# A decoder layer's last stage: division by pairs of tiles, a running count in four steps, a shorter inverse of the routing, shares of work for GpSimd; and a later place for the hats

## The chip, the cores and the metric

The kernel runs on one core of one Trainium2 chip, as one launch. The metric is the device time of an execution in microseconds (us). A profiled execution of the same program gives the trace: busy times, waits, granted TensorE clock and transfers.

## What is computed

One decoder layer over x (32 sequences of 56 tokens, 128 wide; 1792 tokens in all), all in float32:

```python
x = _layernorm(x + attn(x))                 # causal, 16 heads of 8, 4 key heads, cosine-normalised, rotary
x = _layernorm(x + xattn(x, ctx_1024))      # 1500 context rows a sequence
x = _layernorm(x + ffn(x))                  # 8 experts, 2 a token, 280 slots an expert
...
# the end of xattn
gate = sigmoid(attended @ Wgate.T + b_gate)
output = gate * attended + (1.0 - gate) * residual
...
# the routing of ffn
pos = cumsum(onehot, axis=0)[...] - 1; keep = pos < cap
buf = zeros((e, cap, d)).at[e_flat, posc].add(where(keep, xf[tok], 0))
out = gelu(buf @ w1 + b1) @ w2 + b2
y = sum over a token's kept choices of weight * out[e, pos], over the sum of the weights
```

## The kernel before

Three stages follow each other, each a block in which the five engines run their own programs and meet at the end: `self_attention`, `cross_attention`, `mix_and_experts`. Tokens lie as 16 tiles (NT) of 112 rows (TP).

**Cross attention** is a software pipeline over the 32 sequences: `period(i, p)` holds, for sequence p, twelve chunks of scores, exponentials and values, and for later sequences the loading of the context (p + 4, `next_context`), its statistics on VectorE (p + 4, line 1129), its normalisation on ScalarE (p + 3, line 202), its transposes on TensorE (p + 3, line 982), keys, rotation and the running maxima (p + 2 and p + 1, lines 995, 1121, 1019, 1114). Periods run from -4; the negative ones fill the pipeline. SP issues all transfers in the order of its program. It begins with eight loads of the `hats` (27 rows each of the score operand `stack`, line 874) and six of bias rows (line 879), and only then enters its periods: in period -2 the three pieces of context 2 (line 891), each after the transposes that free its half of `xin` (`xT_made`), and the split queries (line 897). The first score product (period 0) waits for the hats and bias rows.

**The last stage** is one long chain through the engines, with little beside it:

- Division (lines 1377, 1528, 1530): for each of 16 tiles TensorE transposes four blocks of the attention's sums into one of two PSUM banks; VectorE takes the reciprocals of 16 denominators and multiplies 128 columns. A bank is free again when the tile two before is done.
- `turn` and `product` (lines 1353, 1362) through Wout and Wgate. GpSimd subtracts `x1` from `gated` (line 1328). After the sigmoid VectorE multiplies all 16 tiles by the gate (line 1547), adds 2·x1 (line 1548), and normalises (lines 139 to 148) into x2. SP keeps x2 in DRAM as `tokens`.
- Routing: the expert counts before each token are two small products (lines 1399, 1400) plus a running sum over tiles, 15 additions of 8 columns one after another (line 1581). The slot numbers are turned into a block of 112 slots (compare with `edge`, count by a reduction, line 1597) and a place within it; the inverse, token by slot, is 32 bf16 products (line 1406) of one-hot rows (line 1606) with two halves, high and low, of the token's number (line 1602). Six small operations (lines 1610 to 1618, after a copy and with a second result) make `back`, where a slot's result goes (row of 2 x 1792), and `pick`, the token that it takes (row of 1792).
- GpSimd issues 20 indirect gathers (line 1334), 112 slots each, and later 20 indirect scatters (line 1342), two for each pair of turned result tiles. Expert products are lines 1426 and 1433; each pair of result tiles is turned (line 1460) after the expert that completes it, and copied by VectorE (line 1641). Slots 1568 to 1791 (pair 7) are complete after expert 6, but are turned behind the products of expert 7.
- Combination, in four groups of four tiles: ScalarE weighs the second choice (line 1506), VectorE the first and adds x2 (line 1666), then adds the two (line 1670), statistics (lines 1672 to 1677), reciprocal and shift (1657, 1658); ScalarE finishes (line 1500). ScalarE's order is: weighted 0, weighted 1, root 0, weighted 2, root 1, finish 0, weighted 3, root 2, finish 1, root 3, finish 2, finish 3.

`Own.link` waits for an operation's own end before the next of its engine; `mark` lets the next start.

## Time and profile before

| | us |
|---|---|
| median of three runs (1144.05, 1144.38, 1152.05) | 1144.38 |
| profiled execution, its own time | 1148.77 |
| span of its trace | 1147.0 |
| busy in the span: TensorE, VectorE, ScalarE, GpSimd | 971.0, 809.6, 760.3, 762.2 |

Span is the time from the first to the last instruction; 1.77 us of the profiled execution lie around it. Busy times are of the whole span; the stages have different limits, so they are read stage by stage. Self attention ends at about 118 us, the last stage begins at about 992 us. Of the forty slices of the span the TensorE clock is below nine tenths in some of the first six and of the last six only.

### The profile page before, as it was taken

The page shows a single profiled execution, that of the slowest core. Times are in us where ns is not written, and L with a number is a line of the kernel's source. Part 1 is how long each engine was busy: PE and PEld are TensorE (multiplying, and loading weights), DVE is VectorE, ACT ScalarE, POOL GpSimd, SP SyncE. Part 2 cuts the span into 40 slices and gives each one's busy share as a digit, 9 for nine tenths or more (in the row PEclk, how much of TensorE's full clock was granted, in tenths as well). Part 3 has the DMA queues.
Part 4 walks back from the last instruction along what each step waited for, and adds up shares of the span by engine and source line. Part 5 has one row for each costly group of instructions (what it writes and reads, how often), then busy time and mean ns, then how long its engine had stood idle before and what let it go on. Part 6 is the DMA issues. An engine that isn't in the chain of part 4 may idle for free. (4 is left out here: it accounts for less than half of the span.)

```text
span 1147.0 us, 32197 instructions
## 1 busy us (share of the span) xinstructions
PE 971.0 (85%) x11036; PEld 708.2 (62%) x11036; DVE 809.6 (71%) x1930; ACT 760.3 (66%) x1269; POOL 762.2 (66%) x674
## 2 busy tenths in 40 slices
PE   6985378999999999999999999999999998653680
PEld 4544146766777777766777777767777777443460
DVE  6554388888778888888778888888888863277224
ACT  5543237877787887887787887887788875321334
POOL 6632378878888877878888877878888863010660
PEclk9886589999999999999999999999999999885695
DMA  7101645666776667666666666666676566451114
GB/s 220 56 17 33 111 112 141 161 173 161 185 177 173 174 165 177 160 167 161 183 174 178 171 169 176 160 168 162 180 171 181 144 148 157 165 210 33 34 41 102
DMA packets 82856, 167.22 MB, mean 146 GB/s; under 512 B 25418, under 2 KB 46570, under 8 KB 82296
## 3 DMA queue, kind: packets, MB, share of 16 engines
q1 hardware_dynamic: 80952, 163.36, 55.2%
q0 software_dynamic: 1280, 2.30, 0.7%
q10 hardware_dynamic: 576, 0.92, 0.2%
q8 instruction: 30, 0.49, 0.2%
q14 instruction: 18, 0.15, 0.0%
HBM read 80.58 MB, written 11.86 MB: 81 GB/s over the span
## 5 line engine op out<-in xcount | busy, mean ns | idle before, releaser
L1114 DVE TENSOR_REDUCE b_mx<-psum 128x1 f32<-128x500 f32 x672 | 427.6, 671 | 119.6 <-PE psum L1019 113.3
L1074 ACT ACTIVATE b_prob<-psum 125x896 f32<-125x896 f32 x384 | 352.1, 918 | 111.4 <-PE psum L969 110.2
L1019 PE MATMUL psum<-b_khi,b_qmax 128*128 128x500 f32 x672 | 247.3, 421 | 38.2 <-DVE b_mx L1114 32.0
L969 PE MATMUL psum<-b_qstack,b_stack 123*125 123x224 f32 x1536 | 260.9, 293 | 4.1 <-DMA b_qstack<-bias_nodes 2.4
L969 PEld LDWEIGHTS psum<-b_qstack,b_stack 123*125 123x125 f32 x1536 | 199.5, 188 | 43.5 <-issue 33.2
L1181 POOL TENSOR_TENSOR b_kt<-b_kt,tab 128x500 f32<-128x500 f32 x96 | 120.4, 1254 | 120.9 <-DVE b_kt L1122 120.9
L952 PEld LDWEIGHTS psum<-b_prob,cross_vx 125*32 125x32 f32 x6144 | 140.6, 110 | 86.6 <-issue 79.9
L202 ACT ACTIVATE xin<-xin,ctx_shift,ctx_rstd 125x128 f32<-125x128 f32 x384 | 170.3, 488 | 28.2 <-POOL ctx_shift L194 28.2
L952 PE MATMUL psum<-b_prob,cross_vx 125*32 125x112 f32 x6144 | 187.6, 262 | 1.5 <-ACT b_o L1057 0.9
L1174 POOL TENSOR_TENSOR b_qstack<-b_qs,ct 96x896 fp32r<-96x896 f32 x96 | 159.7, 1678 | 0.0
L1019 PEld LDWEIGHTS psum<-b_khi,b_qmax 128*128 128x128 f32 x672 | 112.9, 193 | 74.2 <-DVE b_mx L1114 68.6
L1189 POOL TENSOR_TENSOR b_klo<-b_kt,b_khi 128x500 fp32r<-128x500 f32 x96 | 121.6, 1267 | 28.2 <-ACT b_khi L1065 28.0
L1184 POOL TENSOR_TENSOR b_kt<-b_kt 128x500 f32<-128x500 f32 x96 | 120.2, 1252 | 7.5
L995 PE MATMUL psum<-b_xT,wt 128*128 128x500 f32 x192 | 109.6, 653 | 7.6 <-ACT b_xT L1093 4.5
L1007 PEld LDWEIGHTS psum<-wt,b_xT 128*125 128x125 f32 x768 | 99.2, 189 | 8.7 <-DVE b_kt L1122 1.4
L1007 PE MATMUL psum<-wt,b_xT 128*125 128x128 f32 x768 | 100.3, 274 | 1.0 <-DVE b_kt L1122 1.0
L1129 DVE BATCH_NORM_STATS2 ctx_stats<-xin 125x6 f32<-125x128 f32 x372 | 87.8, 278 | 11.7 <-DMA xin<-ctx_in 6.0
L1121 DVE TENSOR_TENSOR b_kt<-psum,tab 128x500 f32<-128x500 f32 x96 | 64.7, 674 | 39.2 <-PE psum L995 39.2
L1093 ACT ACTIVATE b_xT<-psum,wt 128x500 f32<-128x500 f32 x96 | 73.6, 767 | 25.4 <-PE psum L982 25.4
L1083 ACT COPY cross_vx<-psum 125x512 f32<-125x512 f32 x96 | 56.8, 592 | 45.2 <-PE psum L1007 45.2
L194 POOL TENSOR_TENSOR ctx_rstd<-ctx_scaled,whole 125x12 f32<-125x12 f32 x32 | 72.9, 2279 | 2.5
L1122 DVE STREAM_SHUFFLE b_kt<-psum 128x500 f32<-128x500 f32 x96 | 69.1, 720 | 0.0
(201 smaller groups left out, 983.1 us busy)
## 6 DMA issues: line engine op xcount, KB each, us to landing
b_stack<-b_khi SPq DMA_DIRECT2D x256, 187.5 KB, 3.1
b_qstack<-bias_nodes SPq DMA_DIRECT2D x384, 91.0 KB
xin<-ctx_in SPq DMA_DIRECT2D x96, 256.0 KB, 3.6
b_stack<-b_klo SPq DMA_DIRECT2D x128, 187.5 KB, 3.5
c_w<-w SPq DMA_DIRECT2D x2, 2048.0 KB, 12.1
o_sums<-b_o SPq DMA_DIRECT2D x16, 224.0 KB, 3.1
c_o<-o_sums SPq DMA_DIRECT2D x4, 896.0 KB, 7.7
b_qs<-xq_split SPq DMA_DIRECT2D x96, 28.0 KB, 1.9
```

The lines of the kernel that those rows point to most:

```text
L202: act.activation(x, x, ACT.Identity, bias=at["shift"][:, c:c + 1], scale=at["rstd"][:, c:c + 1])\
L952: mm = pe.matmul(psum[32 * j:32 * j + 32, BV, half * OC:(half + 1) * OC], vx[:, n % 2, c, VH * VW * g:VH * VW * g + 32], prob[:, c % 4, OC ...
L969: mm = pe.matmul(psum[0:CH, 2 * (c % 2) + g // 2, GC * (g % 2):GC * (g % 2 + 1)], stack[0:97 + 2 * HAT, n % 2, g, c * CH:(c + 1) * CH], qs ...
L995: pe.matmul(psum[:, BX, 0:KB], W("xk"), xT[:, n % 2, r * KB:(r + 1) * KB], start=True, stop=True).then_inc(k_made, 1)
L1007: mm = pe.matmul(psum[0:CH, BX, c * D:(c + 1) * D], xT[:, n % 2, at:at + CH], W("xv"), start=True, stop=True)
L1019: pe.matmul(psum[:, BK + (seq(0, n) * NU + j) % 2, 0:KB], qmax[:, n % 2, :, :].rearrange("p h q -> p (h q)")[:, 128 * m:128 * (m + 1)], kh ...
L1074: act.activation(prob[:, c % 4, :].rearrange("p (a c) -> p a c", a=2), psum[0:CH, 2 * (c % 2):2 * (c % 2) + 2, 0:HALF], ACT.Exp).then_inc( ...
L1114: dve.tensor_reduce(mx[:, m, r:r + 1], psum[:, BK + (seq(0, n) * NU + j) % 2, 0:KB], AX.X, ALU.max)\
L1174: pool.tensor_tensor(qstack[0:96, n % 2, j, :, :].rearrange("p g (h q) -> p g h q", h=GH), strided(qs[:, n % 2, :, :], [[T, NG], [0, GH], ...
L1181: pool.tensor_tensor(t[:, 1, :], t[:, 1, :], tab[:, 1, r * KB:(r + 1) * KB], ALU.mult)\
L1184: pool.tensor_tensor(t[:, 0, :], t[:, 0, :], t[:, 1, :], ALU.add).then_inc(k_sum, 1)
L1189: pool.tensor_tensor(klo[:, n % 2, cols], kt[:, r, 0, :], khi[:, n % 2, cols].bitcast(F32), ALU.subtract).then_inc(k_split, 1)
```

## The change

Nine things change.

1. `first_rows`: SP issues the hats and the first bias rows at the start of period -1 instead of ahead of all periods.
2. Division takes two tiles at a time, in pairs of banks, with eight banks in turn; the columns come out in another order, and the rows of Wout are permuted on the host to match. TensorE waits for the last division before it turns `att`.
3. GpSimd, after its subtraction, doubles `x1` of the last four tiles, multiplies their `gated` by the gate and adds; VectorE does the same for the first twelve only, and waits for GpSimd before the statistics.
4. The running count is four additions of 128 columns with doubling distance (`run`), in zeros set before.
5. The block of a slot is a multiplication, then the addition and subtraction of a constant that rounds; no reduction.
6. GpSimd makes the high half of `parts`; TensorE's first product of the inverse waits for it.
7. Token numbers count down from 7168, so an empty slot falls out of bounds by itself; `tokens` holds x2 twice (eight DMAs instead of four), so gathers use `back` too and `pick` is gone.
8. Pair 7 is turned and copied ahead of expert 7's second product and its eviction.
9. In groups 1 to 3 of the combination GpSimd adds x2 to the weighted second choice, and VectorE's weighing of the first choice adds that; line 1670 remains for group 0.

```diff
@@ cross_attention, SP
-            for b in range(2):
-                for g in range(NG):
-                    sp.dma_start(stack[96:97 + 2 * HAT, b, g, :].bitcast(F32), hat_dram).then_inc(hat_put, 16)
...
+            def first_rows():
+                for b in range(2):
+                    for g in range(NG):
+                        sp.dma_start(stack[96:97 + 2 * HAT, b, g, :].bitcast(F32), hat_dram).then_inc(hat_put, 16)
+                for n in range(2):
+                    for c in range(QC):
+                        bias(n, c)
...
             def period(i, p):
+                if isinstance(i, int) and p == -1:
+                    first_rows()
@@ mix_and_experts, SP
-                sp.dma_start(token_rows[:, 4 * n:4 * n + 4, :], x2[:, 4 * n:4 * n + 4, :]).then_inc(kept, 16)
+                for c in range(TOPK):
+                    sp.dma_start(token_rows[:, c, 4 * n:4 * n + 4, :], x2[:, 4 * n:4 * n + 4, :]).then_inc(kept, 16)
@@ GpSimd
             pool.tensor_tensor(gated[:], gated[:], x1[:], ALU.subtract).then_inc(less_made, 1)
+            last = slice(NT - 4, NT)
+            pool.wait_ge(less_made, 1)
+            pool.tensor_tensor(x1[:, last, :], x1[:, last, :], x1[:, last, :], ALU.add).then_inc(less_made, 1)
+            pool.wait_ge(less_made, 2)
+            pool.wait_ge(sig_out, 1)
+            pool.tensor_tensor(gated[:, last, :], gated[:, last, :], x2[:, last, :], ALU.mult).then_inc(less_made, 1)
+            pool.wait_ge(less_made, 3)
+            pool.tensor_tensor(gated[:, last, :], gated[:, last, :], x1[:, last, :], ALU.add).then_inc(less_made, 1)
             pool.wait_ge(index_made, 1)
+            pool.tensor_tensor(parts[:, :, 0:NQ], inside, strided(C("high")[0:TP], [[1, TOPK * NT], [0, NQ]]),
+                               ALU.mult).then_inc(less_made, 1)
+            pool.wait_ge(index_made, 2)
...
+            for n in range(1, 4):
+                part = picked[:, 1, 4 * n:4 * n + 4, :]
+                pool.wait_ge(second_weighted, 4 * (n + 1))
+                pool.tensor_tensor(part, part, x2[:, 4 * n:4 * n + 4, :], ALU.add).then_inc(less_made, 1)
@@ TensorE
-                if t >= 2:
-                    pe.wait_ge(att_out, t - 1)
+                if t >= 8 and t % 2 == 0:
+                    pe.wait_ge(att_out, t - 6)
...
+            pe.wait_ge(att_out, NT)
             turn(pe, aT_made, att_out, att, TP, 4)
...
+                if q == 0:
+                    pe.wait_ge(less_made, 5)
...
-                if e >= 1:
+                if e >= 1 and e < E:
                     outcome(e - 1)
+                for whole in ((e - 1,) if e < E else (E - 1, E)):
+                    if whole == E:
+                        outcome(E - 1)
+                    if whole > 0:
+                        pe.wait_ge(z_out, whole)
...
@@ VectorE
-                own.link(dve.reciprocal(strided(rden[:, t % 2, :], [[4, 4], [1, 4]]),
-                                        strided(p, [[32, 4], [128, 4]], HD)))
+                p, over = psum[0:TP, 2 * (g % 4), :], rden[:, g % 2, :]
+                own.link(dve.reciprocal(strided(over, [[8, 4], [1, 8]]), strided(p, [[32, 4], [128, 8]], HD)))
...
+            most = slice(0, NT - 4)
+            own.link(dve.tensor_tensor(gated[:, most, :], gated[:, most, :], x2[:, most, :], ALU.mult))
...
+            dve.wait_ge(less_made, 4)
             layernorm_dve(own, TP, gated, x2, stats, mv, rstd, std_in, (std_out, 1), x2_made)
...
-            for t in range(1, NT):
-                own.link(dve.tensor_tensor(rt[:, 3, t, :], rt[:, 3, t - 1, :], rt[:, 4, t - 1, :], ALU.add))
+            for n in range(4):
+                of = run[:, n % 2]
+                own.link(dve.tensor_tensor(run[:, 1 - n % 2, 8:, :], of[:, 8:, :], of[:, 8 - 2 ** n:8 + NT - 2 ** n, :],
+                                           ALU.add))
...
-            own.mark(dve.tensor_reduce(block_of[:], reached[:, :, 1:NQ], AX.X, ALU.add))
+            own.link(dve.tensor_scalar(block_of[:], slot, 1.0 / TP, 0.5 - 0.5 / TP, ALU.mult, ALU.subtract))
+            own.link(dve.tensor_scalar(block_of[:], block_of[:], WHOLE, None, ALU.add))
+            own.link(dve.tensor_scalar(block_of[:], block_of[:], WHOLE, None, ALU.subtract))
...
+            dve.wait_ge(index_made, 1)
+            own.link(dve.tensor_tensor(parts[:, :, NQ:2 * NQ], inside, ..., ALU.mult))
...
-            own.link(dve.tensor_copy(back[:], found[:, 4, :]))
-            dve.tensor_copy(pick[:], found[:, 5, :]).then_inc(index_made, 1)
+            own.link(dve.tensor_scalar(found[:, 3, :], found[:, 2, :], -1.0, float(NOWHERE), ALU.mult, ALU.add))
+            dve.tensor_copy(back[:], found[:, 3, :]).then_inc(index_made, 1)
...
-                expert_out(e)
+                if e < E - 1:
+                    expert_out(e)
...
+            expert_out(E - 1)
...
+                if n >= 1:
+                    dve.wait_ge(less_made, 5 + n)
```

## Rows read from the trace of the kernel before

**Rows 1.** Timeline of SP from 118 us: start, us, engine, line, transfer, count

```profile
119.98 2.81 SPq L874 DMA_DIRECT2D b_stack<-bias_hats  x8
...
125.80 1.30 SPq L891 DMA_DIRECT2D xin<-ctx_in  x3
```

**Rows 2.** Timeline of VectorE there; in brackets the idle before, and its releaser

```profile
133.50 1.26 DVE L1114 TENSOR_REDUCE b_mx<-psum 128x1 f32<-128x500 f32 x2 [0.71 <-PE psum L1019]
140.73 0.49 DVE L1129 BATCH_NORM_STATS2 ctx_stats<-xin 125x6 f32<-125x128 f32 x2 [5.97 <-DMA xin<-ctx_in]
```

**Rows 3.** Timeline of TensorE there: the third transposes of context 0

```profile
124.04 1.07 PE L982 MATMUL psum<-ct,xin 125*128 125x125 f32 x4 [0.95 <-ACT b_xT L1093]
```

**Rows 4.** The tile xin, 118 to 175 us: its loads

```profile
DMA to landing us min/median/max: 2.6/7.5/14.0
```

**Rows 5.** Line 670 (VectorE, both inputs in SBUF): ns min/median/max of four

```profile
L670 DVE TENSOR_TENSOR a_q<-a_q_ab x4: 624/625/3419, 68.2 to 112.4; 128x448 f32<-128x448 f32 x4
```

**Rows 6.** Timeline of GpSimd at that time

```profile
67.82 3.33 POOL L768 TENSOR_TENSOR a_qbd<-a_qT,ct 128x896 f32<-128x896 f32 x2
```

**Rows 7.** Timeline of the mixing

```profile
1015.16 4.52 POOL L1328 TENSOR_TENSOR c_gated<-c_gated,x 112x2048 f32<-112x2048 f32 x1 [56.05 <-PE psum L1353]
...
1021.28 2.29 DVE L1547 TENSOR_TENSOR c_gated<-c_gated,c_x 112x2048 f32<-112x2048 f32 x1 [1.98 <-ACT c_x L1476]
```

**Rows 8.** The costliest groups: count, busy us, mean ns, idle before

```profile
L1181 POOL TENSOR_TENSOR b_kt<-b_kt,tab 128x500 f32<-128x500 f32 x96 | 120.4, 1254 | 120.9 <-DVE b_kt L1122 120.9
```

**Rows 9.** Timeline of the division: two tiles' transposes, and the turn behind the last

```profile
1001.95 1.14 PE L1377 MATMUL psum<-ct,c_o 128*112 128x128 f32 x8 [0.21 <-DVE c_att L1530]
...
1008.35 1.70 PE L1353 MATMUL psum<-ct,c_att 112*128 112x112 f32 x16
```

**Rows 10.** Timeline of VectorE in self attention: a division of the new shape

```profile
50.76 0.36 DVE L631 RECIPROCAL a_rden<-psum 112x32 f32<-112x32 f32 x1 [1.13 <-PE psum L391]
51.15 0.42 DVE L633 TENSOR_TENSOR a_y<-psum,a_rden 112x256 f32<-112x256 f32 x1
```

**Rows 11.** The tile c_o, 985 to 1012 us: its four loads

```profile
L1299 SPq DMA_DIRECT2D c_o<-o_sums x4: 417/498/809, 992.1 to 993.6; - x4
...
DMA to landing us min/median/max: 4.9/7.7/10.5
```

**Rows 12.** Timeline of VectorE: the running count

```profile
1049.17 0.29 DVE L1579 COPY c_rt<-psum 112x128 f32<-112x128 f32 x1
1049.50 2.98 DVE L1581 TENSOR_TENSOR c_rt<-c_rt 112x8 f32<-112x8 f32 x15
```

**Rows 13.** Timeline of the inverse of the routing

```profile
1055.62 0.79 DVE L1597 TENSOR_REDUCE c_block_of<-c_o 112x32 f32<-112x608 f32 x1
...
1057.29 1.55 DVE L1602 TENSOR_TENSOR c_parts<-c_o,ct 112x640 bf16<-112x640 f32 x2
...
1060.02 3.94 PE L1406 MATMUL psum<-c_parts,c_hot 112*112 112x40 bf16 x32 [11.02 <-DVE c_hot L1606]
...
1065.51 0.18 DVE L1618 CAST c_pick<-c_found 112x20 uint32<-112x20 f32 x1
```

**Rows 14.** Timeline of GpSimd: first scatter of pair 6, last of pair 9

```profile
1110.78 0.94 POOL L1342 DMA_INDIRECT made<-c_xb,c_back  x1 [1.03 <-DVE c_xb L1641]
...
1120.38 0.94 POOL L1342 DMA_INDIRECT made<-c_xb,c_back  x1 [0.31 <-issue]
```

**Rows 15.** Timeline of the combination, groups 1 and 3

```profile
1128.89 1.28 ACT L1506 ACTIVATE c_o<-c_o,c_wk 112x128 f32<-112x128 f32 x4 [1.14 <-DMA c_o<-made]
...
1129.98 1.13 DVE L1666 SCALAR_TENSOR_TENSOR c_att<-c_o,c_wk,c_x 112x128 f32<-112x128 f32 x4
...
1135.22 1.26 ACT L1506 ACTIVATE c_o<-c_o,c_wk 112x128 f32<-112x128 f32 x4
...
1138.29 0.69 DVE L1670 TENSOR_TENSOR c_att<-c_att,c_o 112x512 f32<-112x512 f32 x1
```

**Rows 16.** Line 1426 (expert products): ns min/median/max of 64

```profile
L1426 PE MATMUL psum<-c_xbT,c_w x64: 398/400/837, 1075.1 to 1106.8; 128*128 128x280 f32 x64
```

More of the change, by code:

```diff
@@ L56 @@
 NOWHERE = 4 * N
+WHOLE = 1.5 * 2 ** 23
 FT = F // 128
@@ L881, in bias @@
                   .then_inc(bias_got[n % 2][c % QC], 16)
-            for n in range(2):
-                for c in range(QC):
-                    bias(n, c)
+            def first_rows():
[5 more added lines that the diff above has]
+                        bias(n, c)
             def next_context(i, n, r):
@@ L1218, in mix_and_experts @@
     w1, b1, w2, b2 = ins
-    token_rows = tokens.rearrange("(t p) d -> p t d", p=TP)
+    token_rows = tokens.rearrange("(n t p) d -> p n t d", n=TOPK, p=TP)
     made_rows = made.rearrange("(n t p) d -> p n t d", n=TOPK, p=TP)
@@ L1233, in mix_and_experts @@
         x2T = cT
-        rden = k.sb("c_rden", [TP, 2, NH])
+        rden = k.sb("c_rden", [TP, 2, 2 * NH])
         mv = k.sb("c_mv", [TP, NT, 2])
@@ L1546, in _ @@
             dve.wait_ge(less_made, 1)
-            own.link(dve.tensor_tensor(gated[:], gated[:], x2[:], ALU.mult))
-            own.link(dve.scalar_tensor_tensor(out=gated[:], in0=x1[:], scalar=2.0, in1=gated[:],
-                                              op0=ALU.mult, op1=ALU.add))
+            most = slice(0, NT - 4)
+            own.link(dve.tensor_tensor(gated[:, most, :], gated[:, most, :], x2[:, most, :], ALU.mult))
+            own.link(dve.scalar_tensor_tensor(out=gated[:, most, :], in0=x1[:, most, :], scalar=2.0,
+                                              in1=gated[:, most, :], op0=ALU.mult, op1=ALU.add))
+            dve.wait_ge(less_made, 4)
             layernorm_dve(own, TP, gated, x2, stats, mv, rstd, std_in, (std_out, 1), x2_made)
+            own.mark(dve.memset(run, 0.0))
             dve.wait_ge(l_made, 1)
@@ L1594, in _ @@
             slot = rowf[:].rearrange("p n t -> p (n t)")
+            own.link(dve.tensor_scalar(block_of[:], slot, 1.0 / TP, 0.5 - 0.5 / TP, ALU.mult, ALU.subtract))
+            own.link(dve.tensor_scalar(block_of[:], block_of[:], WHOLE, None, ALU.add))
+            own.link(dve.tensor_scalar(block_of[:], block_of[:], WHOLE, None, ALU.subtract))
+            own.link(dve.scalar_tensor_tensor(out=within[:], in0=block_of[:], scalar=-float(TP), in1=slot,
+                                              op0=ALU.mult, op1=ALU.add))
             own.link(dve.tensor_tensor(reached, strided(slot, [[1, Q], [0, NQ + 1]]),
                                        strided(C("edge")[0:TP], [[0, Q], [1, NQ + 1]]), ALU.is_ge))
[L1597 to L1604 removed]
+            dve.tensor_tensor(inside, reached[:, :, 0:NQ], reached[:, :, 1:NQ + 1], ALU.subtract).then_inc(index_made, 1)
+            dve.wait_ge(index_made, 1)
+            own.link(dve.tensor_tensor(parts[:, :, NQ:2 * NQ], inside,
+                                       strided(C("low")[0:TP], [[1, Q], [0, NQ]]), ALU.mult))
             for q in range(0, Q, 8):
```

82 lines of the change are left out of this document (34 added, 48 removed).

## The prediction

> **What bounds the kernel now.** I read the forty slices first: through the middle TensorE is nearly always busy at full clock, and nothing of the change is issued there, so the periods keep their length and only what happens before and behind them can move. Then the waits and the timeline at the start of cross attention: VectorE stands idle for 5.97 us until 140.73, for a transfer [rows 2]. Then the chain of waits, which is followed back to 992 us: in the last stage it hops from one engine to the next, so there an operation is worth its own duration plus its hand-over. The timelines of that stretch give each operation's price.
>
> **The start (hats later).** SP issues eight hats and six bias rows from 119.98 and comes to context 2 at 125.80 [rows 1]. Its pieces are free to load earlier: the last transposes of context 0 end at 124.04 + 1.07 = 125.11 [rows 3], for the first two pieces earlier. With the hats and bias rows ahead of them in SP's queue the slowest load took 14.0 us, the fastest of that stretch 2.6 [rows 4]. After the change the last piece is issued at about 125.2 and lands, if it takes 2.6 to 5 us, by 130.2. VectorE wants it at 133.50 + 1.26 = 134.76 [rows 2], so the whole wait goes: -6.0 us. Next late is VectorE itself: the products that it reduces next were waiting for it, not it for them. What follows is tied to its operations by semaphores and moves with them into the first periods. The 14 moved issues (5.8 us, rows 1) now stand behind the three pieces and three query loads, from about 125.6 + 1.3 = 126.9 to 132.7; queued behind them on SP is only the loading of context 3, which waits for transposes that come later than that. Their cover is period -1: they are needed at the first score product, one whole period on. If that cover failed, each us of lateness would cost one. Ends: -7.5 (TensorE's clock, low in this stretch, rises earlier too) and 0 (below, a rival).
>
> **Division by pairs.** Now eight transposes take 1.14 us [rows 9] and wait for VectorE. The new shape stands in self attention: 51.15 + 0.42 - 50.76 = 0.81 [rows 10], with a hand-over 0.85 a pair, less than the 1.14, so TensorE and the loads set the pace. The last quarter of the sums is issued by 993.6 and lands by 993.6 + 10.5 = 1004.1 [rows 11]; two pairs behind it are 2.3, the last division 0.85 and a hand-over 0.1: 1007.35 for the turn, now 1008.35 [rows 9]. **-1.0** (0 if the transposes only just keep up, -1.6 if eight take 0.9).
>
> **Mixing.** GpSimd's subtraction of 2048 elements took 4.52 us [rows 7], one of 500 elements 1.254 [rows 8]; 512 elements are between 4.52 / 4 = 1.13 and 1.28, I take 1.28 as the nearer size. The doubling fits behind the subtraction, before the sigmoid is done (just ahead of 1021.28, rows 7). Then VectorE has two operations of 1536 elements, 2.29 x 3/4 = 1.72 each [rows 7], and GpSimd two of 1.28, and all four read two operands from SBUF. Can they run together? Line 670 says no: 0.625 us normally, 3.42 when two GpSimd operations of together 3.33 us were running [rows 5, 6]. It got no turn before both were over. So they queue in whatever order: 2 x 1.72 + 2 x 1.28 + 0.1 = 6.1 against 2 x 2.29 + 0.07 = 4.65 now, and the statistics wait for all: **+1.45**. Run side by side it would be 3.5: -1.1. These are the ends; rows 5 and 6 are nearest.
>
> **Running count.** From the copy to the end of the 15 additions 0.33 + 3.01 = 3.34 us [rows 12]; four additions of 128 columns cost what the copy of 128 does, so 0.33 + 4 x 0.32 = 1.6. The memset moves into an idle of VectorE. **-1.8**, with little doubt.
>
> **Inverse of the routing.** VectorE loses a reduction of 0.79 + 0.03 and one of two products (1.55 / 2 = 0.78) and gains three small operations of 0.18 + 0.03 [rows 13]: -0.9 with the hand-over of the new wait. GpSimd's half of `parts`, 640 elements, costs 1.4 to 1.6 us by the same two rows as above; it reads SBUF, as do VectorE's own half (0.78) and the one-hot rows behind it. They share the way in, so the one-hot rows start 1.5 later: **+0.65** in sum. Without sharing: -0.9. TensorE's products are paced by the one-hot rows and follow as before. Behind the products eight small operations become four, 4 x 0.21: **-0.85**. The doubled `tokens` cost four more DMA issues on SP, which has nothing queued behind them but the read-back of much later; the whole routing lies between them and the first gather, and hides them: nothing. Were it gone, they would cost their landing. Gathers and experts move up as one: the first expert waits for the gathers, the others for TensorE.
>
> **Pair 7 earlier.** GpSimd scatters pair 6 from 1110.78 and issues one every 0.94 + 0.30 [rows 14], so it is free for pair 7 at 1113.27. Pair 7's rows are then two transposes and a copy behind pair 6's, which were ready before 1110.78, so they are there in time. So the last six scatters run without a gap from 1113.27, and the last starts at 1113.27 + 5 x 1.245 = 1119.5 instead of 1120.38: **-0.9**. That is less than the two scatters which move, since GpSimd's own queue is next late. Expert 7's product starts two transposes later (0.3), which that queue hides. Ends -0.3 and -2.
>
> **Combination.** What goes is 0.69 + 0.03 in groups 1 to 3 [rows 15]. But VectorE's weighing now needs GpSimd's sum, which needs ScalarE's weighted choice; before, it ran beside ScalarE. Group 1: weighted at 1128.89 + 1.28 = 1130.17, sum by 1131.55 (1.28 and a hand-over), weighing 1.13 (from 1129.98 now) to 1132.7, where the old order had 1129.98 + 1.13 + 0.72 = 1131.83: 0.9 late. ScalarE finishes group 0 only behind group 1's root, so its weighting of group 3 (1135.22 + 1.26 = 1136.48, rows 15) is late by as much: 1137.4. Then 1.4 for the sum and 1.15 for the weighing: 1139.95, against 1138.29 + 0.69 = 1138.98 now. **+0.95**. Group 2 has slack and gains 0.7, but that only makes VectorE wait in group 3. Ends: -0.7 (if the sum cost nothing) and +1.4.
>
> **Sum.** -6.0 - 1.0 + 1.45 - 1.8 + 0.65 - 0.85 - 0.9 + 0.95 = -7.5. The profiled execution, 1148.77 (span 1147.0 and 1.77 around it), would be 1141.3. It is 0.4% above the median of the runs; the terms are differences, so from 1144.38 I get **1136.9**, 0.66% less.
>
> **The rivals.**
> - *GpSimd and VectorE run side by side.* For it: different instructions, and GpSimd's operations are short. Against it: rows 5 and 6. Mixing then gives -1.1 and the inverse -0.9, 4.1 less: 1132.8. 11%.
> - *The start gains half or less.* The hats are issued under 2 us behind the last piece and share the engines' queues with it; loads there took up to 14.0 [rows 4]. For it: they crowd in. Against it: pieces one and two are then long under way. From a landing after 134.76 each us costs one; halfway, 3 us: 1139.9. 13%.
> - *GpSimd starves.* VectorE's linked operations follow each other within about 0.04 us (1049.17 + 0.29 to 1049.50, rows 12). If GpSimd needs longer than that to take its turn after VectorE's half of `parts`, the four one-hot operations run first, unbroken, and then GpSimd; TensorE's 32 products (3.94, rows 13) come wholly behind it, where now only the last eight do: 3/4 of 3.94 = 3.0 more: 1139.9. Against it: in rows 5 and 6 it was VectorE that starved. 12%. The Trainium skill (SBUF — State Buffer, A bandwidth-pool intuition that's wrong) measured GpSimd getting on about 115 ns after VectorE's end; by that rule the gap of 0.04 us would be too short, and the sum would be this rival's. No row here shows GpSimd waiting behind a run of such operations.
> - *TensorE's clock turns against it: slower.* In the last stage an expert product took 0.40 us in the median and 0.837 at most [rows 16], the upper (2.4 GHz) and the lower (1.2 GHz) of the two granted levels; the slow ones are the first. If the new order, with its pair of transposes and its earlier start, kept it low for longer, each further product would cost 0.44; from 7.5 / 0.44 = 17 on (an expert has eight, with its second matrix), the change is a loss. For five more experts, 40 products, it is +17.5: 1154. Against it: nothing of the change lies among the first experts. 3%.
> - *The clock in the start rises earlier* with the gap gone: 2 us more, 1134.9. 4%.
>
> **How the numbers follow.** My forecast as it stands has 57%. Around it the ends of division (0, -1.6), pair 7, combination and GpSimd's prices, mostly independent, are worth some 2.5 us either way. Two in ten may be left out: the range runs from 1131.5 (side by side, with a little more) to 1142.5 (starving, or a start that gains little). Faster by over 1% means under 1132.9: half of the first rival and a corner of the forecast and of the last, 0.12. Slower by over 1%: the clock, 0.03. Within 1%, which is about what a measurement of this kernel can tell from no change: 0.85.
>
> **What would show it.** Start: VectorE's line 1129 on context 2 without idle ahead, at about 134.8, and the stage's first score product 6 us earlier. Division: the turn 1.0 us earlier, counted from the landing of the first sums. Mixing: VectorE's or GpSimd's records stretched to over 2.5 us, statistics 6.1 us behind the sigmoid; wrong if they follow after 3.6. Count: 1.6 us. Inverse: the first one-hot operation stretched by about 1.5; wrong if TensorE's products begin only behind the fourth. Pair 7: six scatters 1.245 apart without a gap. Combination: VectorE idle, released by GpSimd, ahead of groups 1 and 3. What would make the whole wrong is a first period that is not earlier in spite of the missing wait, or a clock that differs in the last stage.

## The result, and the profile after

Twenty runs of the changed kernel have a median of **1145.88 us** (1141.44 to 1149.90), twenty of the kernel before, run beside them, one of **1152.51**. The ratio is 0.9938, with a 95% interval from 0.9919 to 0.9957. So the change is worth 0.6% (6.6 us by the medians, 7.1 by the ratio), close to the 7.5 that were forecast; but the forecast time, 1136.9, and its upper end, 1142.5, both lie below what was measured. The kernel before takes 1152.5, not the 1144.38 from which the forecast was counted. One later execution of the kernel before, 1549.85 us at a mean granted clock of 0.55, is left out of the ratios and ranges below.

The two profiled executions differ by less than the medians do: 1146.35 (span 1144.5, mean granted clock 0.916) against 1148.77 (1147.0, 0.924). I cut both spans at the same instructions and took differences of their start times. Each row runs from the event that ends the row above it to the one that it names:

| stretch | before | after | difference |
|---|---|---|---|
| to the first transposes of cross attention | 120.01 | 121.48 | +1.47 |
| from there to the first score product (start) | 56.78 | 50.52 | -6.26 |
| from there to the issue of the last stage's first load (periods) | 815.29 | 817.44 | +2.15 |
| to the turn behind the division | 16.27 | 15.02 | -1.25 |
| to the end of the sigmoid | 12.90 | 12.96 | +0.06 |
| to the statistics (mixing) | 4.68 | 5.75 | +1.07 |
| to the first gather (count, inverse, what is found) | 40.69 | 38.29 | -2.40 |
| to the first transposes of gathered rows | 6.84 | 6.72 | -0.12 |
| to the second matrix of expert 0 | 8.44 | 11.02 | +2.58 |
| to the last scatter (with pair 7) | 38.48 | 37.66 | -0.82 |
| to the first weighing | 6.03 | 6.29 | +0.26 |
| to the end of the last finish (combination) | 17.59 | 18.39 | +0.80 |
| to the end | 3.00 | 2.96 | -0.04 |

What the diff touches adds up to -6.26 - 1.25 + 1.07 - 2.40 - 0.82 + 0.80 = -8.86. Three stretches in which it touches nothing of the work took 1.47 + 2.15 + 2.58 = 6.20 longer, the small ones 0.16, and -2.5 is left. The row of granted clock in tenths on the profile's page points the same way: its first three slices (self attention) read 9, 8, 8 before and 8, 7, 7 after. The experiments take up those 6.20.

**The start.** The timeline of SP after: context 2's pieces now come first, hats and bias rows behind them.

```profile
122.58 4.36 SPq L893 DMA_DIRECT2D xin<-ctx_in  x3
...
128.39 2.86 SPq L884 DMA_DIRECT2D b_stack<-bias_hats  x8
131.29 2.57 SPq L876 DMA_DIRECT2D b_qstack<-bias_nodes  x6
```

The timeline of VectorE after, where [rows 2] had an idle of 5.97 us: there is no bracket on its line 1133. Below it, the loads of xin in the stretch of [rows 4]: the median fell from 7.5 to 2.7 us, the maximum from 14.0 to 4.5.

```profile
134.97 1.26 DVE L1118 TENSOR_REDUCE b_mx<-psum 128x1 f32<-128x500 f32 x2 [0.71 <-PE psum L1023]
136.15 0.48 DVE L1133 BATCH_NORM_STATS2 ctx_stats<-xin 125x6 f32<-125x128 f32 x2
...
DMA to landing us min/median/max: 2.6/2.7/4.5
```

TensorE's timelines, first transposes of cross attention and first score product, before and then after: 176.79 - 120.01 and 172.00 - 121.48 are the table's 56.78 and 50.52.

```profile
120.01 1.07 PE L982 MATMUL psum<-ct,xin 125*128 125x125 f32 x4 [8.30 <-PEq L218]
...
176.79 0.68 PE L969 MATMUL psum<-b_qstack,b_stack 123*125 123x224 f32 x4
```

```profile
121.48 1.07 PE L986 MATMUL psum<-ct,xin 125*128 125x125 f32 x4 [8.31 <-PEq L219]
...
172.00 0.67 PE L973 MATMUL psum<-b_qstack,b_stack 123*125 123x224 f32 x4
```

Right behind it this execution lost some of the gain again. The windows around the first period, before and then after (busy time of each engine, then the granted clock, the DMA share and GB/s): at 1.00 throughout before, at 0.91 and 0.92 after, so for some 3.4 us of these twenty (0.18 + 0.16 of ten each) TensorE ran at the lower of its two levels (1.2 instead of 2.4 GHz). The kernel before has the same dip in another execution (0.83 from 180 to 190 us).

```profile
170.00:180.00 10.00, 7.54 (x32) 4.27 (x32) 9.36 (x23) 6.49 (x12) 7.40 (x7) 1.00 0.11 34
180.00:190.00 10.00, 8.48 (x99) 6.17 (x100) 7.57 (x16) 6.53 (x12) 9.35 (x10) 1.00 0.70 181
```

```profile
170.00:180.00 10.00, 7.55 (x57) 4.85 (x59) 9.31 (x20) 5.94 (x9) 9.20 (x11) 0.91 0.48 119
180.00:190.00 10.00, 9.98 (x122) 7.69 (x115) 6.60 (x16) 7.19 (x13) 8.12 (x6) 0.92 0.60 148
```

**The last stage.** The division, answering to [rows 9, 10]: TensorE transposes without a stop until it waits for the last quarter of the sums; the last pair then takes VectorE 0.36 + 0.42 us, and the turn starts 15.02 us behind the first load's issue (989.44) instead of 16.27.

```profile
1001.52 1.96 PE L1399 MATMUL psum<-ct,c_o 128*112 128x128 f32 x16 [0.29 <-DMA c_o<-o_sums]
1004.46 1.75 PE L1375 MATMUL psum<-ct,c_att 112*128 112x112 f32 x16 [0.98 <-DVE c_att L1553]
```

The mixing, answering to [rows 7], in the timelines of VectorE and GpSimd:

```profile
1017.45 1.76 DVE L1570 TENSOR_TENSOR c_gated<-c_gated,c_x 112x1536 f32<-112x1536 f32 x1 [1.98 <-ACT c_x L1501]
1017.57 2.77 POOL L1340 TENSOR_TENSOR c_gated<-c_gated,c_x 112x512 f32<-112x512 f32 x1 [0.59 <-ACT c_x L1501]
1019.24 2.70 DVE L1571 SCALAR_TENSOR_TENSOR c_gated<-x,c_gated 112x1536 f32<-112x1536 f32 x1
1020.41 2.66 POOL L1342 TENSOR_TENSOR c_gated<-c_gated,x 112x512 f32<-112x512 f32 x1
1023.17 3.19 DVE L140 BATCH_NORM_STATS2 c_stats<-c_gated 112x6 f32<-112x128 f32 x16 [1.23 <-POOL c_gated L1342]
```

These rows fit turns: VectorE to 1019.21, GpSimd to 1020.34 (1.13 us of its 2.77), VectorE to 1021.94 (1.60 of its 2.70), GpSimd to 1023.07 (1.13 of its 2.66). Each operation then gets about the time that it would take alone (VectorE 1.72 by three quarters of 2.29, GpSimd 1.13 by a quarter of 4.52), and no two overlap; the four in a row are 5.62 us. If the two engines had shared evenly, VectorE's first operation would be stretched too, and it took 1.76.

Count and inverse, answering to [rows 12, 13]: the count takes 0.28 + 0.03 + 1.27 = 1.58 instead of 3.3. In the inverse GpSimd's half of parts waits for VectorE's, then the first of the four one-hot operations waits for GpSimd's (it takes 2.04 and the others 1.08 each; 5.05 for four where 4.10 is their time alone, below).

```profile
1046.30 0.28 DVE L1603 COPY c_o<-psum 112x120 f32<-112x120 f32 x1 [1.29 <-PE psum L1424]
1046.61 1.27 DVE L1607 TENSOR_TENSOR c_o<-c_o 112x128 f32<-112x128 f32 x4
...
1052.76 0.82 DVE L1631 TENSOR_TENSOR c_parts<-c_o,ct 112x640 bf16<-112x640 f32 x1
1052.81 1.91 POOL L1345 TENSOR_TENSOR c_parts<-c_o,ct 112x640 bf16<-112x640 f32 x1 [29.73 <-DVE c_o L1629]
1053.62 5.05 DVE L1634 TENSOR_TENSOR c_hot<-ct,c_within 112x896 bf16<-112x896 f32 x4
```

The experts, TensorE's timeline after. Eight products at the low level took 4.10 us, at the high level 2.05. Both of the first two experts are slow; before, the second was fast (2.15), as in the row shown under the experiments.

```profile
1068.18 0.98 PE L1441 MATMUL psum<-ct,c_xb 112*128 112x112 f32 x4 [8.52 <-DMA c_xb<-tokens,c_back]
1069.84 4.10 PE L1452 MATMUL psum<-c_xbT,c_w 128*128 128x280 f32 x8 [0.68 <-ACT c_xbT L1513]
1073.73 0.95 PE L1441 MATMUL psum<-ct,c_xb 112*128 112x112 f32 x4
1075.31 4.10 PE L1452 MATMUL psum<-c_xbT,c_w 128*128 128x280 f32 x8 [0.62 <-ACT c_xbT L1513]
1079.20 2.10 PE L1459 MATMUL psum<-c_hid,c_w 128*128 128x280 f32 x8
```

Pair 7, answering to [rows 14]: eight scatters from the first of pair 6 without a gap, 1108.13 to 1116.86, 1.247 apart.

```profile
1108.13 0.94 POOL L1359 DMA_INDIRECT made<-c_xb,c_back  x1 [1.03 <-DVE c_xb L1664]
...
1116.86 0.94 POOL L1359 DMA_INDIRECT made<-c_xb,c_back  x1 [0.30 <-issue]
```

The combination, answering to [rows 15]: VectorE is idle ahead of groups 1 and 3, both times for GpSimd's sum, and ScalarE's weighting of group 3 (line 1531 at 1132.68) stands behind its finish of group 0 (line 1525).

```profile
1126.79 1.26 POOL L1367 TENSOR_TENSOR c_o<-c_o,c_x 112x512 f32<-112x512 f32 x1 [8.98 <-ACT c_o L1531]
...
1128.15 1.14 DVE L1693 SCALAR_TENSOR_TENSOR c_att<-c_o,c_wk 112x128 f32<-112x128 f32 x4 [1.34 <-POOL c_o L1367]
...
1131.12 1.65 ACT L1525 ACTIVATE c_gated<-c_att,c_col,c_rstd 112x128 f32<-112x128 f32 x4
...
1132.68 1.26 ACT L1531 ACTIVATE c_o<-c_o,c_wk 112x128 f32<-112x128 f32 x4
...
1135.38 1.14 DVE L1693 SCALAR_TENSOR_TENSOR c_att<-c_o,c_wk 112x128 f32<-112x128 f32 x4 [1.44 <-POOL c_o L1367]
```

### The profile page after: what moved, and what is told of

It is laid out like the page before. It is cut to its first block and busy times, and to the rows that moved or that the text cites. A ratio compares the mean times of both kernels' runs of the same rounds, so it can differ in the third digit from the quotient of the medians.

```text
span 1144.5 us, 32187 instructions
## 1 busy us (share of the span) xinstructions
PE 977.5 (85%) x11036; PEld 714.4 (62%) x11036; DVE 800.9 (70%) x1897; ACT 760.7 (66%) x1269; POOL 774.9 (68%) x681
## 5 line engine op out<-in xcount | busy, mean ns | idle before, releaser
L986 PE MATMUL psum<-ct,xin 125*128 125x125 f32 x384 | 59.7, 279 | 12.8 <-PEq L219 8.3
```

## The experiments

Eleven kernels, two of them measured twice. Ratios are to runs of the kernel before that went beside them; the last columns come from the one profiled execution of each, cut as in the table above.

| kernel | median us (runs) | ratio, 95% interval | start | periods | gathered rows to expert 0's second matrix | clock in the profile |
|---|---|---|---|---|---|---|
| before | 1152.51 (20) | 1 | 56.78 | 815.29 | 8.44 | 0.924 |
| before, once more | 1152.70 (12) | 1.0001, 0.998 to 1.0021 | 54.31 | 816.87 | 8.93 | 0.921 |
| hats later, alone | 1146.94 (12) | 0.9955, 0.9934 to 0.9976 | 50.54 | 818.06 | 10.95 | 0.915 |
| changed, hats first | 1150.23 (12) | 0.9989, 0.9968 to 1.001 | 56.31 | 815.39 | 9.11 | 0.923 |
| changed | 1145.88 (20) | 0.9938, 0.9919 to 0.9957 | 50.52 | 817.44 | 11.02 | 0.916 |
| changed, no GpSimd shares | 1140.97 (10) | 0.9916, 0.9888 to 0.9945 | 50.32 | 816.10 | 9.12 | 0.927 |
| the same once more | 1143.31 (9) | 0.9920, 0.9891 to 0.9948 | 50.57 | 818.43 | 10.90 | 0.918 |
| changed, group 3 weighted early | 1144.39 (10) | 0.9935, 0.9907 to 0.9963 | 50.45 | 816.30 | 8.80 | 0.923 |
| no shares, ten products added | 1143.01 (9) | 0.9928, 0.9897 to 0.9960 | 50.16 | 816.38 | 6.60 | 0.930 |
| no shares, seven added | 1141.42 (6) | 0.9924, 0.9898 to 0.9949 | 50.48 | 815.02 | 8.34 | 0.929 |
| no shares, four added at the start | 1144.02 (6) | 0.9933, 0.9907 to 0.9959 | 50.03 | 821.26 | 8.80 | 0.920 |
| no shares, four and seven added | 1140.97 (8) | 0.9921, 0.9892 to 0.9950 | 50.52 | 821.48 | 8.08 | 0.928 |
| combined | 1141.43 (9) | 0.9911, 0.9879 to 0.9944 | 50.55 | 819.23 | 6.60 | 0.923 |

**The kernel before, once more** (no edit).

> The kernel before once more, unchanged, beside itself. Theory (the base was off): the three runs that I started from (median 1144.38 us) lay at the low end of its spread; it gives a median of 1150 to 1154, a ratio within 0.3% of 1, and its spans go with the granted clock of the execution (about 1140 to 1145 at 0.927 or more, over 1150 at 0.915 or less). Rival (the base was right and the change gained nothing): a median of 1143 to 1146, as in the first three runs.

Measured: 1152.70, ratio 1.0001. Further runs of the kernel before beside the later experiments have medians of 1152.06, 1152.43 and 1150.86. Of the twenty that stand beside the change, only the two from which the forecast took its median (1144.05 and 1144.38) lie below 1147. In 70 executions of it with a listed clock (all but the last 13), the time goes with the mean granted clock (correlation -0.84; 8.3 us for each 0.01): a median of 1154.0 at 0.917 (17 executions), 1152.1 at 0.920 (14), 1149.1 at 0.923 (3), 1144.6 at 0.927 (2). The work is the same in all of them. Of the 83 listed in all, four lie below 1145, with clocks from 0.925 to 0.927. The base theory holds: times such as the two from which the forecast was counted do occur, but are rare.

**The later hats alone.**

```diff
-            for b in range(2):
-                for g in range(NG):
-                    sp.dma_start(stack[96:97 + 2 * HAT, b, g, :].bitcast(F32), hat_dram).then_inc(hat_put, 16)
...
             def period(i, p):
+                if isinstance(i, int) and p == -1:
+                    first_rows()
```

> The kernel before with the later hats and first bias rows alone, everything else as before. Theory (the start gave all of its 6.0 us; what the profile after lacks is granted clock): 5.5 to 6.5 us below before in the medians (ratio 0.9945), first score product of cross attention 50 to 51 us behind the stage's first transfer instead of 56.8. Rival (the start gains half or less, because the hats crowd the loads): 1 to 3 us below before, ratio 0.998, and VectorE still waits for a piece of context 2.

Measured: 0.9955, 5.2 us by the ratio (2.8 to 7.6), with 50.54 us from the first transposes to the first score product, and no wait on context 2. Within that interval the start gave the 6.0 us that were forecast. By the medians it is 5.1, against the 1152.06 of the runs beside it.

**The changed kernel with the hats first.**

```diff
             def period(i, p):
-                if isinstance(i, int) and p == -1:
-                    first_rows()
...
+            first_rows()
+
             def next_context(i, n, r):
```

> The changed kernel with the hats and first bias rows issued first again, as before; its last stage is the changed one. Theory (the last stage is worth about 1.5 us by its rows): 1 to 3 us below before (ratio 0.998) and 5 to 6.5 above the changed kernel; the wait of about 6 us on context 2 is back. Rival (the last stage's gain is eaten by the clock, as in the one profile): the same as before within 0.5 us.

Measured: 1150.23, ratio 0.9989: 1.3 us below before, with an interval that contains no difference, so the times do not tell the theory from its rival. Above the changed kernel it lies 4.4 by the medians, less than expected, and 5.9 by the two ratios. The wait is back in VectorE's timeline:

```profile
142.21 0.49 DVE L1133 BATCH_NORM_STATS2 ctx_stats<-xin 125x6 f32<-125x128 f32 x2 [5.68 <-DMA xin<-ctx_in]
```

These two kernels bear on the 2.58 us in the experts. The one whose last stage is unchanged (hats alone) has 10.95 there, the one whose last stage is the changed one 9.11. So it is not the new order of the last stage that keeps TensorE's clock low among the first experts. That it is not the later hats either is shown by the kernel without shares, below: with later hats, it has one slow expert in one execution (9.12) and two in the other (10.90). TensorE's lines of the second expert in three executions, first before (fast), then hats alone (slow), then the kernel before once more (fast):

```profile
1079.91 2.15 PE L1426 MATMUL psum<-c_xbT,c_w 128*128 128x280 f32 x8 [0.62 <-ACT c_xbT L1488]
```

```profile
1079.20 3.99 PE L1429 MATMUL psum<-c_xbT,c_w 128*128 128x280 f32 x8 [0.62 <-ACT c_xbT L1491]
```

```profile
1078.78 2.15 PE L1426 MATMUL psum<-c_xbT,c_w 128*128 128x280 f32 x8 [0.62 <-ACT c_xbT L1488]
```

**Without GpSimd's three shares**, twice.

```diff
-            pool.tensor_tensor(gated[:, last, :], gated[:, last, :], x2[:, last, :], ALU.mult).then_inc(less_made, 1)
...
-            pool.tensor_tensor(parts[:, :, 0:NQ], inside, strided(C("high")[0:TP], [[1, TOPK * NT], [0, NQ]]),
-                               ALU.mult).then_inc(less_made, 1)
...
-                pool.tensor_tensor(part, part, x2[:, 4 * n:4 * n + 4, :], ALU.add).then_inc(less_made, 1)
...
+            own.link(dve.tensor_tensor(gated[:], gated[:], x2[:], ALU.mult))
...
+                dve.wait_ge(second_weighted, 4 * (n + 1))
+                own.link(dve.tensor_tensor(four(y, n), four(y, n), picked[:, 1, 4 * n:4 * n + 4, :], ALU.add))
```

> The changed kernel with GpSimd's three shares given back to VectorE (four tiles of the mixing, half of parts, the sums of the combination); the later hats, the division by pairs, the count, the shorter inverse and the earlier pair 7 stay. Theory (GpSimd and VectorE don't read SBUF together, and VectorE waits for GpSimd's sums): statistics 4.65 us behind the sigmoid instead of 5.74, inverse 8.0 instead of 8.5, combination 17.6 instead of 18.4; 2.3 us below the changed kernel, about 9.5 below before (ratio 0.9917). Rival (the shares help, or are hidden): the same as the changed kernel or slower.

> The changed kernel without GpSimd's three shares once more, unchanged, beside the one with the added products. Theory (its gain over the changed kernel, 2.1 us by its rows, is real): 1141 to 1144.5, ratio 0.9905 to 0.9935. Rival (the first ten runs fell well): 1145 or more, ratio 0.994 or above.

Measured: 0.9916 and 0.9920, 9.7 and 9.2 us below before. In the first profile VectorE alone does the mixing in 2.29 + 2.29:

```profile
1014.88 2.29 DVE L1551 TENSOR_TENSOR c_gated<-c_gated,c_x 112x2048 f32<-112x2048 f32 x1 [1.98 <-ACT c_x L1483]
1017.21 2.29 DVE L1552 SCALAR_TENSOR_TENSOR c_gated<-x,c_gated 112x2048 f32<-112x2048 f32 x1
1019.53 3.19 DVE L140 BATCH_NORM_STATS2 c_stats<-c_gated 112x6 f32<-112x128 f32 x16
...
1050.73 4.10 DVE L1615 TENSOR_TENSOR c_hot<-ct,c_within 112x896 bf16<-112x896 f32 x4
```

By the rows of both executions the shares cost 1.07 in the mixing (4.68 against 5.75), 0.2 in the inverse (4.10 for the one-hot operations instead of 5.05, less the 0.75 that the second half of parts adds) and 0.8 in the combination (17.59 and 17.61 against 18.39; 18.81 in the kernel with the hats first): 2.1 us. The ratios say the same (0.9938 against 0.9916 and 0.9920: 2.1 to 2.5 us), but their intervals overlap: the sign is settled by the rows, which came out alike in both, and not by the times.

The two profiles of this one kernel also show how far executions lie apart: spans of 1137.8 and 1146.9, at clocks of 0.927 and 0.918. Of these 9.1 us the second lost 4.5 up to the first transposes of cross attention (119.85 against 124.32), 2.3 in the periods and 1.8 in the experts: the same three stretches as in the 6.20 us between before and after, and more time. So those 6.20 need no cause in the change. That the later hats have no part in them is not shown: in the first period the clock dips in one of the three profiles with the old order and in seven of the ten with the new one.

**Group 3 weighted early.**

```diff
-                if n < 3:
-                    weighted(n + 1)
+                for m in ((1,), (2, 3), (), ())[n]:
+                    weighted(m)
```

> The changed kernel, with ScalarE weighting the choices of group 3 right behind those of group 2, ahead of group 1's root and group 0's finish, and nothing else moved. Theory (the combination lost 0.8 us because ScalarE weights group 3 behind group 0's finish, so that GpSimd's sum and VectorE come late): VectorE's idle of 1.44 us ahead of group 3 goes, the one of 1.34 ahead of group 1 stays, and from the first weighing to the end of the last finish it takes 17.0 us instead of 18.4; in the median 1 to 1.5 us below the changed kernel. Rival (GpSimd's sum shares SBUF with VectorE's weighing, as in the mixing): records of the weighing stretched from 1.14 to over 2, and 17.8 us or more.

Measured: 18.02 us for the combination where 17.0 was expected, and 0.9935, the same as the changed kernel. The theory is right on the cause of the idle stretch ahead of group 3, which is gone; by the size, the rival came true. Of the 1.44 us it took 0.88 back. GpSimd's sums of groups 2 and 3 now follow each other, and a VectorE operation of four elements, 0.16 us elsewhere, takes 1.04 beside the second, with the weighing of group 2 behind it, itself not stretched; and the idle ahead of group 1 was 0.26 longer (1.60):

```profile
1128.86 2.48 POOL L1367 TENSOR_TENSOR c_o<-c_o,c_x 112x512 f32<-112x512 f32 x2 [1.42 <-ACT c_o L1531]
...
1130.32 1.04 DVE L1683 SCALAR_TENSOR_TENSOR c_col<-c_mv,c_rstd 112x4 f32<-112x4 f32 x1
1131.28 1.13 DVE L1693 SCALAR_TENSOR_TENSOR c_att<-c_o,c_wk 112x128 f32<-112x128 f32 x4
```

**Products added on TensorE ahead of the experts**, ten and then seven, on top of the kernel without shares.

```diff
             mm.then_inc(found_made, 1)
             pe.wait_ge(got_f, 64)
+            for n in range(10):
+                pe.matmul(psum[:, 7, 0:500], w1s[:, 0, 0:128], w1s[:, 1, 0:500], start=True, stop=True)
```

> The changed kernel without GpSimd's three shares, and with ten products of 500 columns on TensorE, into a PSUM bank that nothing reads, between the products of the inverse and the first transposes of gathered rows; the output is the same. Theory (in this stretch an execution has one or two experts at the low clock by how it falls, 8.4 to 11.0 us from the first transposes to the second matrix of expert 0 in six profiles, whatever the kernel): the first two experts' products take 0.40 us each at the high clock, that stretch takes 8.0 to 8.5 us every time, 1.2 us below the same kernel without them in the median. Rival (the clock there is not set by what TensorE did just before): expert 0's products still take 0.84, nothing gained, or 1 to 3 us lost because the added products end after the first rows have landed.

> The changed kernel without GpSimd's three shares, with seven added products of 500 columns on TensorE in front of the first transposes of gathered rows instead of ten; the output is the same. Theory (the added products keep the clock high for the experts, and ten took 11.3 us where only 8.5 were idle, so the first transposes came 2.4 us late): seven take 7.9 us, the first transposes start 6.7 to 6.8 us behind the first gather again, the first two experts run at 0.40 us a product, and from the first gather to expert 0's second matrix it takes 15.0 to 15.2 us instead of 15.85 and 17.57 in the two profiles without added products and 15.75 with ten. In the median 1.5 us below those without. Rival (the gathers pace the experts and the clock there hides behind them): 15.7 or more.

Measured in the rows: with ten, the products of the first experts run at the high level (2.15 for eight), but the added ones end late, and from the first gather to expert 0's second matrix it takes 9.15 + 6.60 = 15.75. With seven it takes 6.66 + 8.34 = 15.00, against 15.85 and 17.57 without. TensorE's lines with seven:

```profile
1058.14 8.05 PE L1419 MATMUL psum<-c_w 128*128 128x500 f32 x14
1066.78 0.61 PE L1425 MATMUL psum<-ct,c_xb 112*128 112x112 f32 x4 [0.58 <-DMA c_xb<-tokens,c_back]
1068.06 2.15 PE L1436 MATMUL psum<-c_xbT,c_w 128*128 128x280 f32 x8 [0.68 <-ACT c_xbT L1497]
1071.91 0.60 PE L1425 MATMUL psum<-ct,c_xb 112*128 112x112 f32 x4 [1.69 <-DMA c_xb<-tokens,c_back]
1073.13 2.15 PE L1436 MATMUL psum<-c_xbT,c_w 128*128 128x280 f32 x8 [0.62 <-ACT c_xbT L1497]
```

Both halves of the two expectations came true in the rows: behind the added products TensorE stays at its high level, and the gathers are next late (1.69 us of waiting for rows). The gain expected of the seven in the median, 1.5 us, did not show. In the times nothing can be told: 0.9928 and 0.9924, against 0.9916 and 0.9920.

**Four products added at the end of self attention**, alone and together with the seven.

```diff
                     queries(g - 3, 1)
+            pe.wait_ge(e_made, NP)
+            for n in range(4):
+                pe.matmul(psum[:, 0, 0:GN], W("xq"), xnT[:], start=True, stop=True)
```

> The changed kernel without GpSimd's three shares, with four added products of 448 columns on TensorE at the end of self attention, where it waits 8.3 us for the next stage; the output is the same. Theory (the low clock from 118 us to about 150 costs time in the start, as TensorE's transposes there take 1.07 us instead of 0.62 and each is waited for): the transposes of context 0 take 0.62, and the first score product comes 1 to 4 us earlier than the 50.3 to 50.6 us behind the first transposes that all five profiles with the later hats show. Rival (TensorE's share there is covered by VectorE, or its clock falls back in the idle stretches between): 50 us or more, no change of the time.

> Both additions in one kernel: four products at the end of self attention and seven ahead of the experts, without GpSimd's three shares. Theory: the sum of the two, 2.5 to 5.5 us below the same kernel without them (ratio to before 0.987 to 0.990). Rival: no gain from the first, 1.5 us from the second alone (0.9905 to 0.992).

Measured: the rival. In the kernel with these four alone they take 3.43 us (eight records), TensorE then still waits 5.06 us for the stage, and the first transposes are at the low level as ever (1.06). The start takes 50.03 and 50.52, and the ratios, 0.9933 and 0.9921, are no better than without the products.

```profile
116.61 3.43 PE L478 MATMUL psum<-a_xnT,wt 128*128 128x448 f32 x8
125.10 1.06 PE L989 MATMUL psum<-ct,xin 125*128 125x125 f32 x4 [5.06 <-PEq L219]
```

So the price of the low clock in the start stays untested, since this kernel did not remove it. The ten profiles with the later hats hint that it is small: five have a mean clock of 0.68 over the start and take 50.52 to 50.57 us, five have 0.73 to 0.74 and take 50.03 to 50.48. By my estimate from these clocks that is some 5 to 6 us more at the high level, for 0.25 us less.

Both kernels with these four have the longest periods of all, 821.26 and 821.48, where the kernels without added products have 815.29 to 818.43. In the one with these four alone TensorE was at its low level for part of the last periods (busy times and clock in the windows from 970 to 990 us):

```profile
970.00:980.00 10.00, 7.38 (x92) 6.11 (x96) 0.00 (x0) 4.38 (x6) 0.00 (x0) 0.69 0.27 65
980.00:990.00 10.00, 9.90 (x160) 8.20 (x152) 0.00 (x0) 5.77 (x8) 0.00 (x0) 0.79 0.23 67
```

Whether the four products have to do with that is open: of the others, the combined kernel (819.23) shows such a dip too (0.66 from 970 to 980 us), without them.

**Combined**: the mixing and both halves of parts on VectorE, GpSimd's sums with group 3 weighted early, ten products added.

> The changed kernel with VectorE doing the whole mixing and both halves of parts, GpSimd keeping the sums of the combination, ScalarE weighting group 3 early and TensorE's ten added products. Theory: combination 17.0 us instead of 17.6 without GpSimd's sums; 0.6 us below the one without any share and with the added products, 2 below the one without them: about 1140, ratio 0.990. Rival (the sums cost what they save): no difference from the one without shares and with the added products.

Measured: 1141.43, 0.9911. Its combination took 17.89, so the sums with the early weighting cost 0.3 us instead of gaining 0.6. It is the lowest ratio of all by less than its uncertainty. All six kernels without the shares in mixing and inverse lie between 0.9911 and 0.9933; the simplest of them, with nothing added, is ahead of the kernel before in its times (0.9916 and 0.9920) and of the changed one in its rows (2.1 us), and I would take that one.

## Why the prediction missed, point by point

**The base: this is the step that failed.** "The terms are differences, so from 1144.38 I get 1136.9": the differences were near enough (7.5 against a measured 6.6 to 7.1), but the median of three runs, one of them 8 us from the other two, was not a base for a range of 11 us. The 1148.77 of the profiled execution stood beside them, and I set it aside as 0.4% high; it was 0.3% low against 1152.51. Counted from 1152.5 the same sum gives 1145.0, and 1145.88 was measured. The range carried the doubt of each term and none of the base, which alone was worth 8 us: the runs shown reached from 1144.05 to 1152.05. Why two of those three fell so low is open; the clock of these two executions was not listed. In 83 later executions of the kernel before, four were as fast.

**The sum.** That -7.5 came so near is in part luck. The pair of profiles above has -8.86 in what the diff touches, and a clock that took most of the surplus back. The means over all profiles of either form are -5.4 (start), -1.0 (division), +1.1 (mixing), -2.4 (routing), -0.8 (pair 7) and +1.0 (combination), again -7.5: what the start gained less than forecast, mixing and routing cost less.

**The start, -6.0.** In the profile -6.26, in the kernel with the hats alone -5.2 by the ratio. That VectorE's own chain was next late, as forecast, fits the ten profiles with the later hats, which have 50.0 to 50.6 at two different clocks. What varies is the old order: 56.78, 54.31 and 56.31 in three executions, so 6.0 was its price in one of them and their mean is 5.4 above the 50.4 of the new one. The rival that it gains half or less falls: the slowest load takes 4.5 us, and VectorE no longer waits.

**Division, -1.0.** -1.25 in this pair; in all profiles the old shape takes 16.27, 16.27 and 16.79, the new one 15.02 to 16.04. The last quarter's landing sets the end, as worked out.

**Mixing, +1.45.** Right in kind, a quarter too large: +1.07. GpSimd's operation of 512 elements takes 1.13, the lower of the two sizes that I had (4.52 / 4), and I took 1.28. Side by side, the best rival, falls by the four turns in the rows.

**Count -1.8, inverse +0.65, found -0.85**: together -2.0, measured -2.40. The count and the four small operations came out as forecast; the inverse cost +0.3, as the first one-hot operation was late by 0.97 us (2.04 instead of 1.08) where I had 1.5. "GpSimd starves" falls: GpSimd took its turn right behind VectorE's half of parts (1052.76 + 0.82 = 1053.58), between two linked operations 0.04 us apart, and it was the first one-hot operation that waited. The Trainium skill (SBUF — State Buffer, A bandwidth-pool intuition that's wrong) has the blocked side go on about 115 ns behind VectorE's end, measured on a transfer whose descriptors GpSimd has to write. The gap here was a third of that, and GpSimd's operation still had its turn in it: it ended at 1054.72, 1.14 behind VectorE's half. For this kernel the measurement decides.

**Pair 7, -0.9.** -0.82 to the last scatter, with the eight scatters unbroken.

**Combination, +0.95.** +0.80 (+1.22 in the profile with the hats first), with the two idle stretches ahead of groups 1 and 3 where they were forecast; the early weighting shows that the second came from ScalarE's order, as the working said.

**The clock.** The rival that the new order keeps it low for longer looked true in the one profile (16 slow products instead of 8, 2.58 us) and is not what happened: the same happens with the old last stage, and the kernel without shares has 8 slow products in one execution and 16 in another. What I missed is that two executions of one kernel differ by more than the change moves, 9.1 us in these two profiles. The Trainium skill says the like of the clock's rise (TensorE: Matmul & The Clock Gate, What's actually happening): the count of slow matmuls differs from run to run of the same kernel. The traces agree: 8 or 16 slow products among the first experts with the same instructions (no shares, twice). Nor did the clock in the start rise earlier with the gap gone, the last rival: it is back at 1.00 by 148 us before and by 152 after.

## What to carry to other kernels

Before counting a change off a base, ask how far the runs of the unchanged kernel lie apart: where three of them span 8 us, either the range takes that in, or the forecast is given as a difference. Two profiles are compared stretch by stretch between the same instructions; a stretch in which the change leaves the work alone tells how much of their difference may be the execution's, and a second profile of one of the kernels tells whether it is. And an operation with two SBUF operands that moved from VectorE to GpSimd took turns here with VectorE's own operations of that kind, so all three shares cost time; a row with a stretched duration shows where that happens.

## What the runs showed of the hardware

- In 83 executions of the kernel before, on three chips, the mean granted clock lies between 0.913 and 0.927 and the time between 1144 and 1160 us. The low level comes and goes in five places: self attention (it ends between 119.4 and 124.3 us in the eleven profiles in which it is the same code; the clock is lower in its first slices where it ends late in the two profiles compared above), the start, the first period (816.87 us of periods with a clock of 0.83 from 180 to 190 us in one execution of before, 815.29 with 1.00 in another), the last periods (0.66 to 0.69 over the lowest ten us in three of the thirteen profiles, all with added products), and the first two experts.
- In the mixing and the inverse VectorE and GpSimd alternate by whole operations, each time the one that is waiting next, even where VectorE's next operation is ready 0.03 to 0.04 us behind its last. Where GpSimd's next was ready without a gap, in one merged row [rows 5, 6], VectorE waited for two of its operations. The price falls on whatever work with two SBUF operands VectorE has next, even on four elements (1.04 us instead of 0.16); the statistics beside GpSimd's sums were not stretched (0.87 for four with and without).
- Ten added products right behind the products of the inverse ran at the high level (11.29 us for 20 records, 0.56 each), and the experts' products behind them too. Behind the four at the end of self attention, which end at 120.04 us, the granted clock is 1.00 from 118 to 122 us and 0.99 to 124, while TensorE waits, and 0.50 from there to 144, though its work begins at 125.10.
